# Attention and expert kernel: rows of the stacked scores operands interleaved by six, and waits of the tensor engine moved

## What was changed

The place `i` of dimension `d` moves from row `16i + d` to row `6d + i` of `qst` and `kst`, so that each stacking DMA writes 16 partitions that are six apart instead of 16 neighbours; the number, size and order of the DMAs stay. On TensorE, three transposes (`transpose_o` at step 6, `transpose_values` at steps 10 and 14) with their waits go from before `scores_for_max` to behind it, and `project_out` at step 14 with its wait to the end of the step, behind `values`. In the start-up, the wait for the output weights (`w_loaded`) goes from before the first `scores` to the first `project_out`, and half of `project_q(1, 0)` goes behind `transpose_max(0)`.

```diff
--- before.py
+++ after.py
@@ -28,8 +28,9 @@
 
 ROWS_QK = 6 * DH
 ROWS_ST = ROWS_QK + 2
-ROWS_OF_Q = ((0, 16, 32), (48, 64), (80,))
-ROWS_OF_K = ((0, 48, 80), (16, 64), (32,))
+PLACES = 6
+ROWS_OF_Q = ((0, 1, 2), (3, 4), (5,))
+ROWS_OF_K = ((0, 3, 5), (1, 4), (2,))
 X_BEGINS = (0, 2, 4, 6)
 LEAD = 8
 CH = 4
@@ -164,7 +165,7 @@
                 for n, ready in ((0, k_hi), (1, k_mid), (2, k_lo)):
                     sp.wait_ge(ready, 1)
                     for at in ROWS_OF_K[n]:
-                        dst = kst[0][at:at + DH, :, :].rearrange("p g t -> p (g t)")
+                        dst = kst[0][at:ROWS_QK:PLACES, :, :].rearrange("p g t -> p (g t)")
                         sp.dma_start(dst, k3[0][:, n, :]).then_inc(k_stacked, DMA)
 
             def stack_q0(c):
@@ -172,7 +173,7 @@
                 for n, ready in ((0, q0_hi), (1, q0_mid), (2, q0_lo)):
                     sp.wait_ge(ready, c + 1)
                     for at in ROWS_OF_Q[n]:
-                        dst = qst[0][at:at + DH, c::C, :]
+                        dst = qst[0][at:ROWS_QK:PLACES, c::C, :]
                         sp.dma_start(dst, q0_parts(c)[n]).then_inc(q0_stacked[c], DMA)
 
             def next_ctx(b):
@@ -268,14 +269,14 @@
                     act.wait_ge(st_ready, (b - 1) * H)
                 act.wait_ge((q_hi, q_mid, q_lo)[n], q_counts(b, 1) + 1)
                 for at in ROWS_OF_Q[n]:
-                    dst = qst[b % 2][at:at + DH, :, :].rearrange("p h t -> p (h t)")
+                    dst = qst[b % 2][at:ROWS_QK:PLACES, :, :].rearrange("p h t -> p (h t)")
                     act.dma_start(dst, q3[b % 2][:, n, :]).then_inc(q_stacked, DMA)
 
             def stack_k(b, n):
 
                 act.wait_ge((k_hi, k_mid, k_lo)[n], b + 1)
                 for at in ROWS_OF_K[n]:
-                    dst = kst[b % 2][at:at + DH, :, :].rearrange("p g t -> p (g t)")
+                    dst = kst[b % 2][at:ROWS_QK:PLACES, :, :].rearrange("p g t -> p (g t)")
                     act.dma_start(dst, k3[b % 2][:, n, :]).then_inc(k_stacked, DMA)
 
             def x0_evac(t):
@@ -671,6 +672,8 @@
                 m.then_inc(ot_full, 1)
 
             def project_out(b, t, cs):
+                if b == 0 and t == 0 and 0 in cs:
+                    pe.wait_ge(w_loaded, 2 * DMA)
                 for c in cs:
                     if c == 0:
                         pe.wait_ge(ot_empty, b * TT + t + 1)
@@ -735,9 +738,6 @@
                     else:
                         pe.wait_ge(mt_empty, 2)
                     transpose_max(chunk_at(b, j))
-                if j == 6 and b:
-                    pe.wait_ge(mt_empty, b * NC + 3)
-                    transpose_o(b - 1, 0)
                 if j == 7 and b:
                     pe.wait_ge(ot_empty, (b - 1) * TT + 1)
                     transpose_o(b - 1, 1)
@@ -761,9 +761,6 @@
                         project_out(b - 1, 0, (2, 3))
                     pe.wait_ge(ovt_empty, b * C + 1)
                     transpose_max(chunk_at(b, j))
-                if j == 10:
-                    pe.wait_ge(mt_empty, b * NC + 4)
-                    transpose_values(b, 1)
                 if j == 11 and b < NB - 2:
                     if b:
                         pe.wait_ge(fc_empty, (b - 1) * TT + 1)
@@ -782,20 +779,32 @@
                         else:
                             pe.wait_ge(ovt_empty, b * C + 2)
                         transpose_max(chunk_at(b, j))
+                if j == 15 and b:
+                    project_out(b - 1, 1, (1, 2, 3))
+
+            def late_items(b, j):
+
+                if j == 6 and b:
+                    pe.wait_ge(mt_empty, b * NC + 3)
+                    transpose_o(b - 1, 0)
+                if j == 10:
+                    pe.wait_ge(mt_empty, b * NC + 4)
+                    transpose_values(b, 1)
                 if j == 14:
                     if b < NB - 1:
                         pe.wait_ge(mt_empty, b * NC + 5)
                     else:
                         pe.wait_ge(ovt_empty, b * C + 2)
                     transpose_values(b, 2)
+
+            def last_items(b, j):
+
                 if j == 14 and b:
                     if b < NB - 2:
                         pe.wait_ge(qp_empty, q_counts(b + 2, 1) + 1)
                     else:
                         pe.wait_ge(fc_empty, (b - 1) * TT + 1)
                     project_out(b - 1, 1, (0,))
-                if j == 15 and b:
-                    project_out(b - 1, 1, (1, 2, 3))
 
             pe.wait_ge(ident_ready, 2)
             for _ in range(20):
@@ -823,12 +832,12 @@
                 if j == 2:
                     pe.wait_ge(xt_empty, TT + 1)
                     transpose_x(1, 1)
-                    pe.wait_ge(v_empty, 1)
-                    project_q(1, 0, range(C))
-            project_q(1, 0, range(C, 2 * C))
+            pe.wait_ge(v_empty, 1)
+            project_q(1, 0, range(C // 2))
+            pe.wait_ge(xt_empty, 2 * TT)
             transpose_max(0)
+            project_q(1, 0, range(C // 2, 2 * C))
             pe.wait_ge(kst_ready, 1)
-            pe.wait_ge(w_loaded, 2 * DMA)
 
             for b in range(NB):
                 for j in range(J):
@@ -836,10 +845,12 @@
                     side_items(b, j)
                     for b1, j1 in maxima_of(b, j):
                         scores_for_max(b1, j1)
+                    late_items(b, j)
                     if j == 0 and b:
                         values(b - 1, G - 1)
                     elif j and j % 2 == 0:
                         values(b, j // 2 - 1)
+                    last_items(b, j)
             values(NB - 1, G - 1)
             pe.wait_ge(ovt_empty, NB * C - 1)
             transpose_values(NB - 1, 3)
```

## What the kernel has to compute

```python
qh = (layernorm(x) @ Wq.T) -> 32 heads x 16
kh, vh = ctx @ Wk.T, ctx @ Wv.T -> 8 groups x 16, each used by 4 heads
score = einsum('bhqd,bhkd->bhqk', qh, kh) / sqrt(16)
x = x + (softmax(score) @ vh) @ Wfc.T + bfc
x = x + ffn(layernorm(x))   # 32 experts, top 4, silu(g) * u, plus 0.05 * a second set of experts
```

## Where the time went without the edit

| | |
|---|---|
| time, median of 3 runs | 1194.41 us (1192.06 to 1197.83) |
| the profiled execution, its own time | 1198.28 us |
| its span | 1196.5 us |
| PE busy | 1048.2 us (88%) |
| DVE, ACT, POOL busy | 420.0, 348.5, 296.9 us |
| mean granted TensorE clock | 0.934 of full speed |

### Profiler output for the unedited kernel

One profiled execution on the slowest core, in us unless ns is written; L12 is line 12 of the kernel. 1 busy time (PEld: TensorE's weight loads), 2 busy tenths in 40 slices (PEclk: granted clock), 3 DMA queues, 4 the chain that ended last, 5 costly groups with the idle time before them and its releaser, 6 DMA issues.

```text
span 1196.5 us, 19012 instructions
## 1 busy us (share of the span) xinstructions
PE 1048.2 (88%) x5518; PEld 670.9 (56%) x5520; DVE 420.0 (35%) x1039; ACT 348.5 (29%) x643; POOL 296.9 (25%) x387
## 2 busy tenths in 40 slices
PE   7677979797979788862699999999999999999995
PEld 6545646455555444541466666666666566666663
DVE  4466546474646472459211111111111111111110
ACT  2134434243444354213222222222222222222221
POOL 2101010110102000011134444334343443434332
PEclk9789989898989898885799999999999999999998
DMA  6445050505051400284175577676757567676443
GB/s 206 156 62 60 27 63 23 65 22 67 20 76 22 55 2 1 91 305 187 38 211 144 142 205 210 180 202 177 213 142 209 139 200 203 157 209 169 116 72 54
DMA packets 51449, 146.65 MB, mean 123 GB/s; under 512 B 9552, under 2 KB 18896, under 8 KB 47056
## 3 DMA queue, kind: packets, MB, share of 16 engines
q1 hardware_dynamic: 20096, 85.67, 20.1%
q0 software_dynamic: 17632, 42.74, 18.3%
q10 hardware_dynamic: 13680, 17.70, 10.1%
HBM read 100.73 MB, written 29.36 MB: 109 GB/s over the span
## 4 chain that ended last, share of the span: by engine, by line
PE 49%; DMA 1%; issue 1%; POOL 0%; ACT 0%; DVE 0%; POOLq 0%; ACTq 0%
PE y_ps L1407 17%; PE g_ps L1390 14%; PE u_ps L1390 14%; PE xt_ps L1383 3%; PE at_ps L1399 2%; DMA xg<-xd,gidx 1%; POOL out_x L1294 0%; ACT yb L1326 0%; POOL gidx L1277 0%; ACT xT L1315 0%; DVE aT L1348 0%; ACT sg L1319 0%; DVE a L1361 0%; DVE a L1362 0%; POOLq L1301 0%
## 5 line engine op out<-in xcount | busy, mean ns | idle before, releaser
L1407 PE MATMUL y_ps<-W,aT 128*128 x468 | 215.6, 597 | 1.1 <-DVE aT L1348 0.8
L467 DVE TENSOR_REDUCE mx<-s 128x2 f32<-128x512 f32 x256 | 163.4, 682 | 120.8 <-PE s L621 120.6
L338 ACT ACTIVATE pt<-stp 128x512 f32<-128x512 f32 x256 | 139.3, 597 | 224.0 <-PE stp L635 224.0
L1294 POOL DMA_INDIRECT out_x<-yb,yidx x78 | 125.3, 1607 | 297.0 <-DMA out_x<-yb,yidx 129.7
L1390 PE MATMUL g_ps<-W,xT 128*128 x624 | 183.3, 437 | 0.9 <-ACT xT L1315 0.9
L1390 PE MATMUL u_ps<-W,xT 128*128 x624 | 181.2, 433 | 0.0
L1390 PEld LDWEIGHTS u_ps<-W,xT 128*128 128x128 f32 x624 | 119.0, 191 | 49.9 <-issue 0.8
L1390 PEld LDWEIGHTS g_ps<-W,xT 128*128 128x128 f32 x624 | 113.5, 192 | 39.0 <-issue 2.5
L635 PE MATMUL stp<-qst,kst 98*128 98x256 bf16 x512 | 82.1, 285 | 55.1 <-DMA qst<-nm 48.3
L1361 DVE TENSOR_TENSOR a<-u_ps,sg 128x192 f32<-128x192 f32 x78 | 27.9, 358 | 291.3 <-ACT sg L1319 291.3
L1407 PEld LDWEIGHTS y_ps<-W,aT 128*128 128x128 f32 x468 | 83.5, 192 | 77.3 <-issue 77.3
(11 more groups left out here) (172 smaller groups left out, 960.4 us busy)
## 6 DMA issues: line engine op xcount, KB each, us to landing
W<-in_wts SPq DMA_DIRECT2D x32, 2048.0 KB, 8.1
qst<-q ACTq DMA_DIRECT2D x42, 256.0 KB, 8.0
ctxT<-in_ctx SPq DMA_DIRECT2D x8, 512.0 KB, 3.4
xd<-r_xn SPq DMA_DIRECT2D x16, 256.0 KB, 2.0
out_x<-xs SPq DMA_DIRECT2D x1, 4096.0 KB, 13.9
kst<-k ACTq DMA_DIRECT2D x42, 64.0 KB, 4.1
xs<-in_x ACTq DMA_DIRECT2D x1, 2560.0 KB, 11.6
qst<-nm SPq DMA_DIRECT2D x128, 2.0 KB
```

What stands on the lines that cost most here:

```text
L338: act.activation(pt[g % 2][:, 2 * (j % 2) + r, :, :], stp[n % STP][:, :, :], ACT.Exp, scale=DH ** -0.5).then_inc(exp_done, 1)
L467: dve.tensor_reduce(mx[j // CH % 2][:, h:2 * G:G], s1[r][:, :, :], AX.X, ALU.max)\
L1294: pool.indirect_dma_start(out[:, :], bass.IndirectOffsetOnAxis(yidx[p][:, :], 0), yb[p][:, :], None, compute_op=ALU.add).then_inc(y_added, ...
L1407: m = pe.matmul(y_ps[:, :], aT[p][:, c, :], W[:, bass.ds(buf, 1), GW + c * D:GW + (c + 1) * D].rearrange("p a d -> p (a d)"), start=(c == ...
```

## Timing with the edit

Faster: a run takes 4.6% less time than it did.

The changed kernel takes 1140.07 us (1139.16 to 1140.53) against 1194.06 us before, both medians of four executions: a ratio of 0.9543, 95% interval 0.9519 to 0.9568, a gain of 54.0 us. The profiled spans, 1138.3 us against 1196.5 us, differ by 58.2 us, since the profiled execution of the kernel before took 1198.28 us, more than its median.

The account below looks back on a forecast made before the run. Attention was taken as bound by TensorE's fixed sequence, idling for row maxima held up by stacking copies. Waits 39, clock 9 and start-up 2 made 50 us, less some 3 us returning: 1147 us, range 1137 to 1168 us.

Parts of the forecast that it names:

- The main cause: Stacking copies in attention: rows six apart double the rate, so copies ending near 121 us end near 113.5 us.
- the rival: Stacking copies: source or descriptors limit them, waits stay, moved transposes cost some 1 us a batch: 1203 us; slower 0.03.
- The clock: TensorE after the waits: 4.1 us at granted clock 0.57 costs 1.8 us; six such go, 9 to 11 us.
- The waits that stay: Second scores' waits for the row maxima in attention: 8 us of 46.8 stay, so 39 us go.
- The start-up: The 6.8 us wait for the output weights gives back only about 2 us; the maxima's DMA lands little earlier.
- The return in waits for VectorE: TensorE in attention: some 3 us of the gain return as waits for VectorE.
- the moved transposes: Transposes moved behind other work on TensorE: their waits were 0.2 us there, so nothing either way.

## Review

### Why the prediction was right

The forecast was 1147 us in a range of 1137 to 1168 us; the kernel took 1140.07 us. The direction, the cause and the range held; several terms of the sum were mis-sized, and their errors went in both directions.

**The main cause, as forecast.** Writing the 16 rows of a copy six partitions apart nearly doubles its rate, and TensorE no longer waits behind the copies for the row maxima. With only the rows changed the kernel took 1141.75 us (0.9539 of before); with the old rows and only the waits, transposes and projections of TensorE moved it took 1196.78 us (1.0002). The 256 KB copies land in 4.4 us instead of 8.0, and the waits for the maxima fall from 48.3 us to 5.2 us behind the start-up.

**Why the copies hurt something that isn't theirs.** The maxima are 2 KB DMAs issued by SyncE, the copies 256 KB DMAs issued by ScalarE. In the stretch that was read, the maxima were ready at 108.4 us and TensorE could use them at 121.0 us; after the change this way took 5.7 us instead of 12.5. The Trainium skill ("DMA: Bandwidth & Descriptors", section "Issuing engines are not separate DMA queues") says that DMAs of all issuing engines share the same 16 DMA engines; the trace agrees, for the copies' queue had filled 93.3% of them while the maxima were late. That the copies' length is the cost, and not something that the layout does to the matmuls, was shown by halving the bytes of ScalarE's copies of q in the old rows (whose stacked q then held stale or misplaced values): the waits for the maxima fell to 5.6 us, and attention went from 447.4 to 388.8 us.

**Why spreading the rows doubles the rate.** The copies kept their source, their bytes and their packets (13680 packets, 17.70 MB on their queue, before and after); only the rows that they write differ. So the rival, that the source or the descriptors limit the copies, falls. With 16 neighbouring rows full engines moved about 120 GB/s, with rows two apart about 200, with rows six apart about 210. So it is neighbours that hold each other up, and how far the copy reaches over the partitions is of little weight: two apart, within 31 partitions instead of 91, the kernel took 1145.76 us. The Trainium skill ("SBUF — State Buffer", section on the DMA port swizzle) lets four neighbouring partitions share one port and gives partitions 0..15 four ports and 0..31 eight, with asymptotes of about 109 and 218 GB/s. The trace agrees with the doubling; the old rows came out somewhat above the first figure. Sharing among four neighbours isn't the whole limit, though: two rows of a copy lie in each such group when they are two apart and never more than one when they are six apart, and yet the rates are nearly the same. An experiment in which the rows lie far apart and still share few ports was not made, so the ports are an explanation that fits the doubling, not one that was isolated.

**The clock: right in kind, too small.** The forecast took six stretches of 4.1 us at a granted clock of 0.57 and put 9 us into the sum. Measured: TensorE's busy time in the attention fell by 13.4 us for the same matmuls (370.3 to 356.9), at 0.98 of full clock instead of 0.92. One stretch after one wait was read and multiplied; the busy time of the whole part would have bounded it better.

**The waits that stay: too large.** The forecast left 8 us and let 39 us go; 5.2 us were left of 48.3, so 43.1 us went.

**The start-up: a gain that the times don't show.** The forecast gave 2 us for moving the wait for the output weights, as the maxima's own DMA would land little earlier. That was so: 6.1 us of waiting for the maxima stand where 6.8 us for the bias load stood. The first scores began 4.1 us earlier in the profile, 39.5 instead of 43.6 us. But with only TensorE's waits and work moved, 3.5 us of such a lead ended in a time ratio of 1.0002, and with only the rows changed, so without the lead, the time can't be told from that of the whole change (1141.75 and 1140.07 us).

**The return in waits for VectorE: right to allow for, wrong in size.** The forecast took 3 us; waits for the reduction of the maxima grew by 10.8 us, from 8.2 to 19.0. With the rows alone they stayed at 8.1 us, so they come from the moved work, not from a faster TensorE: 42 of the 61 waits, 12.9 us, are in the scores right ahead of a moved transpose. The forecast had the moved transposes at nothing either way and left out the 5.7 us of waits ahead of the moved output projection, which are gone. The new waits replace other idle time: TensorE's idle time in the attention is 37.0 us with the moved work and 34.3 us without.

**What is luck.** In the attention part 43.1 us of waits for the maxima, 13.4 us of clock, 5.7 us ahead of the moved projection and some 2 us of small waits were gained and 10.8 us lost, 53.5 us in all. That the forecast's 47 us lies within 7 us of the 54.0 us measured is in part because errors offset each other: 8.5 us too little from the waits for the maxima and the clock and 7.8 us from waits that it didn't count, against 7.8 us too little for the return.

### What to carry to other kernels

Look then for the small, urgent DMA that shares the engines, since the price shows in its wait and in the clock after it, not in the copies. And measure each half of a change alone: the larger part of this diff's lines moved only idle time about, with a time ratio of 1.0002.

### What the runs showed of the hardware

- Copies between on-chip buffers into 16 neighbouring partitions held at about 120 GB/s with full DMA engines; two apart gave about 200 and six apart about 210 GB/s.
- DMAs of 2 KB beside such copies were held up by them: in one stretch it took 12.5 us from the finished maxima to their use with the copies at about 120 GB/s, and 5.7 us in the same stretch of the program with the copies at about 210 GB/s.
- One stop of TensorE of 7.1 us (113.8 to 120.9 us of the kernel before) was followed by 4.1 us at a mean granted clock of 0.57, most of it at the lower of its two levels, 1.2 GHz; behind a stop of 0.40 us (after the change) the clock stayed at 1.00. Over the attention the clock was worth 13.4 us, a quarter of the gain.
- Work left out of one part can lengthen another: with half of each copy of q left out, and so other values in the scores, the experts ran 80 tiles instead of 78, some 14 us more.
